# Decoder layer on 8 cores: the end of its quantized layer in another order and with other steps

## The chip, the cores and the metric

One Trainium2 chip, 8 cores. Each core computes one of the 8 sequences of the batch by the same program; nothing is exchanged between them. The metric is the device time of the slowest core in microseconds.

## The reference

The input of a core is x, 512 tokens by 512 features, float32. Three residual layers follow each other, each on a layer-normed x:

```python
x = x + attn(_layernorm(x), ...)            # RWKV mix: a recurrence over time, gated, times Wo
x = x + xattn(_layernorm(x), ctx_768, ...)  # 16 heads over 77 context tokens, then relu(o @ W1 + b1) @ W2 + b2
x = x + ffn(_layernorm(x), weight_q, weight_scale, bias)

amax = jnp.max(jnp.abs(x2d), axis=-1, keepdims=True)          # ffn, x2d = the normed x
x_scale = jnp.maximum(amax, EPS) / 127.0
x_q = jnp.clip(jnp.round(x2d / x_scale), -128, 127).astype(jnp.int8)
out = (x_q @ weight_q.T) * x_scale * weight_scale + bias      # int32 accumulation
```

Layer norm is (x - mean) / sqrt(var + 1e-5) with no weights. The change lies in the last layer, and in the adds just ahead of it.

## The kernel before

The program is written engine by engine. Each engine has one list of instructions in an order set by hand, and semaphores join the lists. There is no planner: an instruction runs when everything ahead of it on its engine has been issued and its waits are met. The 512 tokens are 4 tiles of 128 (g = 0 to 3; `LAST` is 3), and two tiles make a half. All but the last layer handles half 0 before half 1. Products in float32 accuracy take three matmuls each (high times high, low times high, high times low).

What runs around the change, for the second half (tiles 2 and 3):

- TensorE: `attend(1)`, the first layer of the MLP (`hidden`, lines 409 to 411), its second layer (`mlp(1, 0)` for tile 2, `mlp(1, 1)` for tile 3, lines 447 to 449), then the quantized layer. `mlp(1, 1)` makes its 512 output columns in two parts of 256, the first in `bank_r[1]`, the second in `bank_m[0]`. `quantized_transposes(g)` (line 460) turns a tile of rounded numbers by four transposes of 128x128 into PSUM, `linear(g)` (line 472) multiplies it with the int8 weights in bf16 by four accumulating matmuls of 512 columns (tile 3: twice four of 256 columns, into two banks). Tiles 0 and 1 are transposed within `hidden(1)`; their `linear(0)` and `linear(1)` stand behind `mlp(1, 1)`. `keep_clock(16)` (line 264) is 16 transposes whose result nobody reads, between `linear(2)` and the transposition of tile 3.
- VectorE, for each tile: `add_hidden` (tile 3: `add_last_hidden` in two column halves, line 705) adds the MLP's output to x; `bn_stats` and `bn_aggr` give mean and variance; `add_epsilon`; `center` subtracts the mean (line 717) and takes the largest magnitude (line 719); `quantize` makes the step from that maximum and 1/sqrt(var + eps) (lines 726, 728), its reciprocal (730), multiplies the normed tile by it and rounds by adding 1.5 * 2^23 (733), and subtracts that again, clips, and writes bf16 (736). At the end `scale_product` (742) multiplies a product by the step and the weight scale and `finish` (752) adds it to x.
- ScalarE: `scale_centered` (980) multiplies the centred tile by 1/sqrt(var + eps) into `normed`, `copy_quantized` (992) copies a transposed tile from PSUM to SBUF, `scale_product` (987) handles the products of tiles 0 and 1.
- GpSimd: `deviations` (1051) is (var + eps) ** -0.5, one column; `add_bias` (1146) adds the last bias to x; `weigh_product` (1151) multiplies the products of tiles 0 and 1 by the weight scale; the last adds of tile 0 (1214) and of the first half of tile 3 (1219).
- SyncE issues five stores in this order: tile 2, tile 1, tile 0, tile 3's columns 0 to 255, tile 3's columns 256 to 511. Each waits for its own add, and those behind wait with it.

The orders around the change:

```python
            mlp(1, 1)                    # TensorE
            linear(0)
            quantized_transposes(LAST - 1)
            linear(1)
            linear(LAST - 1)
            keep_clock(END_ROUNDS)
            quantized_transposes(LAST)
            linear(LAST)
```

Of the kernel before, what the change touches and what calls it, by code (L numbers as in the profile page):

```python
# [20 lines left out]
P = 128  # L21
# [29 lines left out]
ROUND = 1.5 * 2.0 ** 23  # L51
SCALE = float(HD) ** -0.5
# [26 lines left out]
def decoder(nc, a):  # L79
    with ExitStack() as ctx:  # L80
# [8 lines left out]
        neghalf, zero = sb("neghalf", [P, 1]), sb("zero", [P, 1])  # L89
# [28 lines left out]
        amax, qs, qr = sb("amax", [P, NS]), sb("qs", [P, NS]), sb("qr", [P, NS])  # L118
# [28 lines left out]
        bank_qt = [bank_s[:, s, 0:NC * P // 2].bitcast(BF16).rearrange("p (c n) -> p c n", c=NC) for s in range(SUB)]  # L147
        bank_x2 = (bank_r, bank_m)
# [4 lines left out]
        normed = [prob[:, s].rearrange("p h m -> p (h m)")[:, 0:C] for s in range(SUB)]  # L153

# [60 lines left out]
        centered, qm_ready = sem("centered"), sem("qm_ready")  # L215
# [8 lines left out]
        @block.sync  # L224
        def _(sp):
            for g in range(SUB):
                sp.dma_start(x[:, g], a["x"][g * P:(g + 1) * P, :]).then_inc(x_loaded[g], 16)
            sp.dma_start(columns[:], a["columns"]).then_inc(columns_loaded, 16)
            sp.dma_start(ctx_wk[:], a["ctx_wk"]).then_inc(ctx_loaded, 16)

            for d in range(NC):
                for m in (K, V, R):
                    sp.dma_start(w_mix[:, d, m], a["w_mix"][d, :, m]).then_inc(mix_loaded[m][d], 16)
                if d == 0:
                    for g in range(SUB, NS):
# [24 lines left out]
        def _(pe):  # L260
# [268 lines left out]
        def _(dve):  # L529
# [182 lines left out]

            def center(g):

                tokens, one = xn[:, g // SUB, g % SUB, :], slice(g, g + 1)
                dve.wait_ge(mv_ready, 2 * NS + g + 1)
                nc.vector.tensor_scalar(tokens, x[:, g, :], mv[:, 2, g, 0:1], None, ALU.subtract).then_inc(centered, 1)
# [3 lines left out]
            def quantize(g):  # L721

                tokens, one = normed[g % SUB], slice(g, g + 1)
# [5 lines left out]
                dve.wait_ge(qs_ready, g + 1)  # L729
                nc.vector.reciprocal(qr[:, one], qs[:, one]).then_inc(qr_ready, 1)  # L730
                dve.wait_ge(qr_ready, g + 1)
                dve.wait_ge(xn_ready, 2 * NS + g + 1)
                nc.vector.tensor_scalar(tokens, tokens, qr[:, one], ROUND, ALU.mult, ALU.add).then_inc(rounded, 1)
                need(dve, qt_full, g - SUB + 1)
                dve.wait_ge(rounded, g + 1)
                nc.vector.tensor_scalar(xq[:, g % SUB, :], tokens, ROUND, Q_MAX, ALU.subtract, ALU.min).then_inc(xq_ready, 1)

            def scale_product(g, n):
# [3 lines left out]
                nc.vector.scalar_tensor_tensor(out=xn[:, g // SUB, g % SUB, cols], in0=bank[:, cols], scalar=qs[:, g:g + 1],  # L742
                                               in1=qscale[:, cols], op0=ALU.mult, op1=ALU.mult).then_inc(acc_ready, 1)

            def finish(g, n):
                cols = bank_lin[g][n][1]
                dve.wait_ge(x2b_ready, g + 1)
# [4 lines left out]
                nc.vector.tensor_tensor(x[:, g, cols], x[:, g, cols], xn[:, g // SUB, g % SUB, cols], ALU.add  # L752
                                        ).then_inc(out_ready[g + n], 1)
# [77 lines left out]
            for g in range(SUB):  # L831
                quantize(g)
            add_hidden(LAST - 1)
# [3 lines left out]
            quantize(LAST - 1)  # L837
            add_last_hidden(1, bank_m[0])
# [3 lines left out]
            finish(LAST - 1, 0)  # L842
            finish(1, 0)
# [5 lines left out]
        def _(act):  # L849
# [122 lines left out]
            def scale_centered(g):  # L972


                tokens = xn[:, g // SUB, g % SUB, :]
                act.wait_ge(rstd_ready, 2 * NS + g + 1)
                act.wait_ge(centered, g + 1)
                act.wait_ge(pt_full, HALVES * PAIRS)
                need(act, xq_ready, g - SUB + 1)
                nc.scalar.activation(normed[g % SUB], tokens, ACT.Copy, scale=rstd[:, 2, g:g + 1]).then_inc(xn_ready, 1)  # L980
# [48 lines left out]
            for g in range(SUB):  # L1029
                scale_centered(g)  # L1030
# [4 lines left out]
            for g in range(SUB, NS):  # L1035
                if g == LAST - 1:
                    scale_centered(g)
                    scale_product(0)
                    copy_quantized(g)
                else:  # L1040
                    scale_centered(g)
                    scale_product(1)
                    copy_quantized(g)

        @block.gpsimd
        def _(pool):
# [96 lines left out]
            def add_bias(g, l, bias, ready):  # L1143

                pool.wait_ge(xn_ready, NS * l + g + 1)
                nc.gpsimd.tensor_tensor(x[:, g, :], x[:, g, :], bias[:], ALU.add).then_inc(ready, 1)

# [5 lines left out]
            for const, value in ((neghalf, -0.5), (zero, 0.0), (cap, BONUS_CAP), (ident, 0.0)):  # L1153
                nc.gpsimd.memset(const[:], value).then_inc(const_ready, 1)
# [55 lines left out]
            for g in range(SUB):  # L1210
# [6 lines left out]
            pool.wait_ge(x2b_ready, NS)  # L1217
            pool.wait_ge(acc_ready, 2)
            nc.gpsimd.tensor_tensor(x[:, LAST, cols], x[:, LAST, cols], xn[:, LAST // SUB, LAST % SUB, cols], ALU.add
# [40 lines left out]
```

## Time and profile before

| | |
|---|---|
| runs, median of 3 | 176.09 us (175.59 to 176.16) |
| the profiled execution | 176.09 us |
| its span, slowest core (core 4) | 174.1 us |
| spans of the cores | 172.3 to 174.1 us |
| granted TensorE clock, cores | 0.988 to 0.997 |
| busy share of the span, core 4 | TensorE 89%, VectorE 72%, GpSimd 60%, ScalarE 51% |

The 2.0 us between the profiled execution's own time and its span lie ahead of the first and behind the last instruction. Both are of the same execution, so a change in the span carries over to the time. A timeline row gives the start in us from the span's start and the duration; rows with xN merge N instructions and give the time from the first one's start to the last one's end. Matmuls are pipelined: a row's duration is longer than the distance to the next one's start.

### The profile page before, as it was taken

Reading aid. Unit: us, or ns where it says so; the run is one execution under the profiler, and the core shown is the slowest. Engines: PE = TensorE matmul, PEld = TensorE weight load, DVE = VectorE, ACT = ScalarE, POOL = GpSimd, SP = SyncE. Lnnn points to the kernel's source line nnn. Section 1 sums busy time; section 2 is a strip of 40 time slices with the busy share of each in tenths; the row PEclk is TensorE's granted clock in tenths of the full one; section 3 lists DMA queues with packets and bytes.
Section 4 is the critical chain, followed back from the end, with each engine's and each line's share of the span. In section 5 each row is a group of like instructions: output and inputs, shape, how many; then the busy total and the mean of one; then the engine's idle time right before and its main releaser. Section 6 shows DMA issues by size and latency. Waiting matters only on the chain.

```text
span 174.1 us, 2682 instructions; the slowest of 8 cores (172.3 to 174.1 us)
## 1 busy us (share of the span) xinstructions
PE 155.0 (89%) x921; PEld 127.1 (73%) x922; DVE 126.2 (72%) x223; ACT 88.6 (51%) x230; POOL 104.5 (60%) x121
## 2 busy tenths in 40 slices
PE   0459999999999989989979999988999999999960
PEld 0359888887864879954659759977887599989540
DVE  2680089999995799999799849977497191019894
ACT  8243366284872072685465779548705737601510
POOL 1380776989989984877257997603552065324491
PEclk9999999999999999999999999999999999999995
DMA  4899999950000000493100200000000000000005
GB/s 129 220 307 327 344 317 281 348 176 2 0 0 4 0 0 0 133 319 102 52 0 0 62 4 0 2 0 4 0 0 0 0 4 0 0 4 0 0 28 213
DMA packets 7452, 14.71 MB, mean 84 GB/s; under 512 B 656, under 2 KB 1424, under 8 KB 7440
## 3 DMA queue, kind: packets, MB, share of 16 engines
q1 hardware_dynamic: 7440, 14.56, 26.4%
q8 instruction: 7, 0.11, 0.3%
q14 instruction: 5, 0.04, 0.2%
HBM read 13.51 MB, written 1.05 MB: 84 GB/s over the span
## 4 chain that ended last, share of the span: by engine, by line
PE 49%; DVE 29%; issue 8%; ACT 5%; DMA 5%; POOL 1%; SPq 1%; DVEq 0%; POOLq 0%; ACTq 0%
PE bank_s L287 12%; DVE w_lo L627 5%; DMA ctx_wk<-in_ctx_wk 5%; PE bank_r L318 4%; PE bank_r L449 4%; PE bank_r L447 4%; PE bank_r L448 4%; PE bank_r L295 3%; PE bank_s L383 3%; PE bank_s L374 2%; DVE smax L656 2%; PE bank_m L409 2%; PE bank_m L411 2%; PE bank_m L410 2%; DVE sums L593 2%
## 5 line engine op out<-in xcount | busy, mean ns | idle before, releaser
L287 PE MATMUL bank_s<-xm,w_mix 128*128 128x256 f32 x192 | 44.4, 392 | 0.1
L287 PEld LDWEIGHTS bank_s<-xm,w_mix 128*128 128x128 f32 x192 | 37.7, 198 | 6.1 <-issue 0.5
L1140 POOL TENSOR_TENSOR h_lo<-ht,h_hi 128x512 fp32r<-128x512 f32 x8 | 11.0, 1382 | 15.3 <-ACT h_hi L970 15.1
L1051 POOL TENSOR_TENSOR rstd<-vareps,neghalf 128x1 f32<-128x1 f32 x12 | 7.7, 648 | 17.9 <-DVE vareps L532 17.9
L409 PE MATMUL bank_m<-oT_hi,w_hi 128*128 128x256 f32 x64 | 18.4, 287 | 0.0
L411 PE MATMUL bank_m<-oT_hi,w_lo 128*128 128x256 f32 x64 | 17.9, 280 | 0.0
L410 PE MATMUL bank_m<-oT_lo,w_hi 128*128 128x256 f32 x64 | 17.9, 279 | 0.0
L869 ACT ACTIVATE k<-bank_s 128x256 f32<-128x256 f32 x8 | 3.1, 384 | 25.1 <-DVE eb L579 25.1
L929 ACT ACTIVATE prob<-bank_s,offset 128x77 f32<-128x77 f32 x32 | 9.9, 342 | 8.2 <-DVE offset L660 8.2
L1126 POOL TENSOR_TENSOR w_lo<-w_raw,w_hi 128x512 fp32r<-128x512 f32 x8 | 11.7, 1481 | 1.9 <-ACT w_hi L892 1.2
L409 PEld LDWEIGHTS bank_m<-oT_hi,w_hi 128*128 128x128 f32 x64 | 12.0, 188 | 0.9 <-issue 0.8
L615 DVE RECIPROCAL den<-den 128x256 f32<-128x256 f32 x7 | 12.3, 1753 | 0.2
L410 PEld LDWEIGHTS bank_m<-oT_lo,w_hi 128*128 128x128 f32 x64 | 12.1, 188 | 0.0
L411 PEld LDWEIGHTS bank_m<-oT_hi,w_lo 128*128 128x128 f32 x64 | 12.0, 188 | 0.0
L449 PE MATMUL bank_r<-w_lo,h_hi 128*128 128x512 f32 (+1 forms) x32 | 11.7, 366 | 0.0
L447 PE MATMUL bank_r<-w_hi,h_hi 128*128 128x512 f32 (+1 forms) x32 | 11.7, 366 | 0.0
L448 PE MATMUL bank_r<-w_hi,h_lo 128*128 128x512 f32 (+1 forms) x32 | 11.7, 366 | 0.0
L942 ACT ACTIVATE probT<-bank_s 77x512 f32<-77x512 f32 x12 | 6.7, 589 | 8.1 <-PE bank_s L374 8.1
L698 DVE TENSOR_TENSOR x<-x,bank_r 128x512 f32<-128x512 f32 x3 | 2.1, 686 | 12.0 <-PE bank_r L449 12.0
L318 PE MATMUL bank_r<-wo,rw 128*128 128x512 f32 x24 | 10.6, 593 | 0.0
L1131 POOL TENSOR_TENSOR prob<-prob,sinv 128x616 f32<-128x616 f32 x4 | 6.1, 1524 | 6.3 <-DVE sinv L679 6.3
L541 DVE BATCH_NORM_STATS2 stats<-x 128x6 f32<-128x512 f32 x11 | 7.6, 691 | 2.6 <-DMA x<-in_x 2.4
(169 smaller groups left out, 432.1 us busy)
## 6 DMA issues: line engine op xcount, KB each, us to landing
w_raw<-in_xW SPq DMA_DIRECT2D x2, 2048.0 KB, 14.3
w_mix<-in_w_mix SPq DMA_DIRECT2D x12, 256.0 KB, 9.4
x<-in_x SPq DMA_DIRECT2D x4, 256.0 KB, 6.1
wo<-in_WoT SPq DMA_DIRECT2D x1, 1024.0 KB, 12.9
wq_raw<-in_xWq SPq DMA_DIRECT2D x1, 1024.0 KB, 15.8
ctx_wk<-in_ctx_wk SPq DMA_DIRECT2D x1, 883.5 KB, 8.3
wv<-in_xWv SPq DMA_DIRECT2D x1, 768.0 KB, 14.8
out<-x SPq DMA_DIRECT2D x3, 256.0 KB, 2.1
```

The source lines that it names most:

```text
L287: last = nc.tensor.matmul(bank_unit(m, n % 2), w_mix[:, d, m, c, :], xm[:, h, m, c, :], start=(c == 0), stop=(c == NC - 1))
L318: last = nc.tensor.matmul(bank_out[h][s][:], rw[:, h, d, r], wo[:, d, :], start=(d == 0), stop=(d == NC - 1))
L409: nc.tensor.matmul(out, w1_hi[:, c, cols], oT_hi[:, c, :], start=(c == 0), stop=False)
L410: nc.tensor.matmul(out, w1_hi[:, c, cols], oT_lo[:, c, :], start=False, stop=False)
L411: last = nc.tensor.matmul(out, w1_lo[:, c, cols], oT_hi[:, c, :], start=False, stop=(c == NC - 1))
L447: nc.tensor.matmul(bank[:, cols], h_hi[:, e, r], w2_hi[:, e, cols], start=(e == 0), stop=False)
L448: nc.tensor.matmul(bank[:, cols], h_lo[:, e, r], w2_hi[:, e, cols], start=False, stop=False)
L449: last = nc.tensor.matmul(bank[:, cols], h_hi[:, e, r], w2_lo[:, e, cols], start=False, stop=(e == NF - 1))
L615: nc.vector.reciprocal(inverse(n), den[:]).then_inc(inv_ready, 1)
L929: last = nc.scalar.activation(prob[:, s, head], bank_s[:, c, col:col + M], ACT.Exp, scale=SCALE, bias=offset[:, s, head:head + 1], accum_o ...
L1126: nc.gpsimd.tensor_tensor(w1_lo[:, i, cols], w1_raw[:, i, cols], w1_hi[:, i, cols].bitcast(F32), ALU.subtract).then_inc(w1_ready, 1)
L1140: nc.gpsimd.tensor_tensor(h_lo[:, 2 * i:2 * i + 2, :], ht[:, i % H_SLOTS], h_hi[:, 2 * i:2 * i + 2, :].bitcast(F32), ALU.subtract).then_in ...
```

## The change

- VectorE: the step is made from the centred tile's maximum alone, without 1/sqrt(var + eps), and the centred tile in `xn` is rounded; ScalarE's `scale_centered` goes. The factor of the product, which needs the root, is made later (`product_scale`).
- Tile 3: each half of its add gives the sum of its rows as an accumulator output; the mean comes from the two sums. Its variance comes from a square with accumulator on ScalarE. The rounded tile in float32 is transposed; the subtraction, the clip and the conversion to bf16 read the transposed tile from PSUM (`last_quantized`, in two halves), in place of ScalarE's copy.
- TensorE: `linear(0)` and `linear(1)` stand ahead of `mlp(1, 0)`. Tile 3's product is made half by half of the contraction.
- Tiles 0 and 1 are finished ahead of tile 2's add, GpSimd's `weigh_product` moves ahead of tile 2's `deviations`; the last add of tile 2 goes to GpSimd, that of tile 0 to VectorE. Tile 3's bias is added into another buffer, in two halves. The stores go out in order of tiles.

```diff
+Q_FLOOR = Q_EPS * LN_EPS ** 0.5
...
+        bank_last_qt = bank_s[:, LAST % SUB, :], bank_r[SUB - 1]
...
+        last_x2b = xn[:, 0, 0, :]
...
-            for g, n in ((2, 0), (1, 0), (0, 0), (LAST, 0), (LAST, 1)):
+            for g, n in ((0, 0), (1, 0), (2, 0), (LAST, 0), (LAST, 1)):
...
+                if g == LAST:
+                    pe.wait_ge(rounded, NS)
+                    pe.wait_ge(qt_copied, g - SUB + 1)
+                    for c in range(NC):
+                        last = nc.tensor.transpose(bank_last_qt[c // 2][:, c % 2 * P:(c % 2 + 1) * P], normed[s][:, c * P:(c + 1) * P], ident[:])
+                        if c % 2:
+                            last.then_inc(qt_full, 1)
+                    return
...
+                if g == LAST:
+                    for i in range(2):
+                        pe.wait_ge(halves_copied, i + 1)
+                        for bank, cols in bank_lin[g]:
+                            for c in range(2 * i, 2 * i + 2):
+                                last = nc.tensor.matmul(bank[:, cols], xqT[:, s, c, :], wint[:, c, cols],
+                                                        start=(c == 0), stop=(c == NC - 1))
+                            if i == 1:
+                                last.then_inc(lin_full, 1)
+                    return
...
+            for g in range(SUB):
+                linear(g)
             mlp(1, 0)
             mlp(1, 1)
 
-            linear(0)
             quantized_transposes(LAST - 1)
-            linear(1)
             linear(LAST - 1)
             keep_clock(END_ROUNDS)
             quantized_transposes(LAST)
...
-                nc.vector.tensor_tensor(x[:, LAST, cols], x[:, LAST, cols], bank[:, cols], ALU.add).then_inc(x2_ready, 1)
-                dve.wait_ge(x2_ready, NS + i)
-                nc.vector.bn_stats(last_stats[:, i, :], x[:, LAST, cols]).then_inc(stats_ready, 1)
-                if i == 1:
-                    dve.wait_ge(stats_ready, 3 * NS + 1)
-                    nc.vector.bn_aggr(mv[:, 2, LAST, :], last_stats[:]).then_inc(mv_ready, 1)
-                    add_epsilon(2, LAST)
+                nc.vector.scalar_tensor_tensor(out=x[:, LAST, cols], in0=x[:, LAST, cols], scalar=0.0, in1=bank[:, cols],
+                                               op0=ALU.add, op1=ALU.add, accum_out=last_sums[:, i:i + 1]).then_inc(x2_ready, 1)
...
+                if g == LAST:
+                    dve.wait_ge(x2_ready, NS + 1)
+                    nc.vector.tensor_scalar(last_mean[:], last_sums[:, 0:1], last_sums[:, 1:2], 1.0 / C, ALU.add, ALU.mult
+                                            ).then_inc(mean_ready, 1)
...
             def quantize(g):
...
+                nc.vector.tensor_scalar(step[:, one], amax[:, one], Q_FLOOR, 1.0 / Q_MAX, ALU.max, ALU.mult).then_inc(step_ready, 1)
+                dve.wait_ge(step_ready, g + 1)
+                nc.vector.reciprocal(qr[:, one], step[:, one]).then_inc(qr_ready, 1)
...
+                nc.vector.tensor_scalar(normed[g % SUB], tokens, qr[:, one], ROUND, ALU.mult, ALU.add).then_inc(rounded, 1)
+                if g == LAST:
+                    return
...
+            def last_quantized(i):
+
+                dve.wait_ge(qt_full, LAST + i + 1)
+                dve.wait_ge(lin_full, LAST - SUB + 1)
+                nc.vector.tensor_scalar(xqT[:, LAST % SUB, 2 * i:2 * i + 2, :], bank_last_qt[i][:, COLS[0]].rearrange(
+                    "p (c n) -> p c n", c=2), ROUND, Q_MAX, ALU.subtract, ALU.min).then_inc(halves_copied, 1)
...
             for g in range(SUB):
                 quantize(g)
+            for g in range(SUB):
+                product_scale(g)
+            for g in range(SUB):
+                finish(g, 0)
             add_hidden(LAST - 1)
             statistics(2, LAST - 1)
             center(LAST - 1)
             add_last_hidden(0, bank_r[SUB - 1])
             quantize(LAST - 1)
+            product_scale(LAST - 1)
             add_last_hidden(1, bank_m[0])
             center(LAST)
             quantize(LAST)
             scale_product(LAST - 1, 0)
-            finish(LAST - 1, 0)
-            finish(1, 0)
+            for n in range(2):
+                last_quantized(n)
+            product_scale(LAST)
             for n in range(2):
                 scale_product(LAST, n)
             finish(LAST, 1)
...
+            def square_last():
+
+                act.wait_ge(centered, NS)
+                act.wait_ge(av_done, HALVES * PAIRS)
+                nc.scalar.activation(vals[:], xn[:, LAST // SUB, LAST % SUB, :], ACT.Square, accum_out=last_squares[:]
+                                     ).then_inc(squares_ready, 1)
+                act.wait_ge(squares_ready, 1)
+                act.wait_ge(const_ready, 5)
+                nc.scalar.activation(vareps[:, 2, LAST:NS], last_squares[:], ACT.Identity, bias=lneps[:], scale=1.0 / C
+                                     ).then_inc(vareps_ready, 1)
...
             rectify(1, range(2, 4))
-            for g in range(SUB, NS):
-                if g == LAST - 1:
-                    scale_centered(g)
-                    scale_product(0)
-                    copy_quantized(g)
-                else:
-                    scale_centered(g)
-                    scale_product(1)
-                    copy_quantized(g)
+            for g in range(SUB):
+                scale_product(g)
+            copy_quantized(LAST - 1)
+            square_last()
...
             split_h(1, range(4))
+            for g in range(SUB):
+                weigh_product(g)
             deviations(2, LAST - 1)
             add_bias(LAST - 1, 2, qbias, x2b_ready)
+            bias_last(0)
             deviations(2, LAST)
-            for g in range(SUB):
-                weigh_product(g)
-            add_bias(LAST, 2, qbias, x2b_ready)
-            pool.wait_ge(product_weighed, 1)
-            nc.gpsimd.tensor_tensor(x[:, 0, :], x[:, 0, :], xn[:, 0, 0, :], ALU.add).then_inc(out_ready[0], 1)
+            bias_last(1)
+            pool.wait_ge(acc_ready, 1)
+            pool.wait_ge(x2b_ready, LAST)
+            nc.gpsimd.tensor_tensor(x[:, LAST - 1, :], x[:, LAST - 1, :], xn[:, 1, 0, :], ALU.add).then_inc(out_ready[LAST - 1], 1)
```

`bias_last(i)` is the bias add of one column half of tile 3 into `last_x2b`; its second half waits for tile 3's rounding as well. `product_scale(g)` holds the two one-column instructions of lines 726 and 728. A one-column memset (`lneps`) is added to GpSimd's start. In `finish`, tile 3's second half reads its product from the PSUM bank in which `scale_product` left it.

## Rows read from the trace of the kernel before

**Rows 1.** The page's head: span of the profiled execution.
```profile
span 174.1 us, 2682 instructions; the slowest of 8 cores (172.3 to 174.1 us)
```

**Rows 2.** Busy time by stretch, core 4: us (and instructions) of each engine, PEclk, DMA.
```profile
150.30:161.70 11.40, 11.40 (x74) 10.29 (x75) 5.18 (x13) 2.19 (x4) 3.62 (x4) 1.00 0.01 1
...
162.00:168.00 6.00, 4.85 (x35) 3.07 (x33) 5.51 (x13) 3.07 (x5) 4.61 (x5) 1.00 0.00 0
```

**Rows 3.** Timeline of TensorE, last 13 us: start, duration, engine, line, what.
```profile
161.43 0.28 PE L449 MATMUL bank_m<-w_lo,h_hi 128*128 128x256 f32 x1
...
163.95 1.02 PE L472 MATMUL bank_r<-wint,xqT 128*128 128x512 bf16 x4 [0.27 <-ACT xqT L992]
164.81 1.91 PE L264 MATMUL bank_s<-ident 128*128 128x128 f32 x16
166.97 0.40 PE L460 MATMUL bank_s<-identb,xq 128*128 128x128 bf16 x4 [0.25 <-DVE xq L736]
168.05 0.61 PE L472 MATMUL bank_m<-wint,xqT 128*128 128x256 bf16 x4 [0.69 <-ACT xqT L992]
```

**Rows 4.** Timeline of VectorE, last 18 us.
```profile
156.10 0.69 DVE L698 TENSOR_TENSOR x<-x,bank_r 128x512 f32<-128x512 f32 x1 [11.72 <-PE bank_r L449]
...
161.82 0.42 DVE L705 TENSOR_TENSOR x<-x,bank_m 128x256 f32<-128x256 f32 x1 [0.16 <-PE bank_m L449]
...
163.06 0.48 DVE L717 TENSOR_SCALAR xn<-x,mv 128x512 f32<-128x512 f32 x1
163.57 0.69 DVE L719 TENSOR_REDUCE amax<-xn 128x1 f32<-128x512 f32 x1
...
164.54 0.15 DVE L728 TENSOR_SCALAR qs<-qs 128x1 f32<-128x1 f32 x1
...
164.92 0.54 DVE L733 TENSOR_SCALAR prob<-prob,qr 128x512 f32<-128x512 f32 x1
165.57 1.34 DVE L736 TENSOR_SCALAR xq<-prob 128x512 bf16<-128x512 f32 x1
166.83 0.74 DVE L742 SCALAR_TENSOR_TENSOR xn<-bank_r,qs,qscale 128x512 f32<-128x512 f32 x1
167.67 2.58 DVE L752 TENSOR_TENSOR x<-x,xn 128x512 f32<-128x512 f32 x2
170.17 0.47 DVE L742 SCALAR_TENSOR_TENSOR xn<-bank_m,qs,qscale 128x256 f32<-128x256 f32 x1
...
171.14 0.65 DVE L752 TENSOR_TENSOR x<-x,xn 128x256 f32<-128x256 f32 x1
```

**Rows 5.** VectorE's second rounding (line 736): its four instructions, ns min/median/max.
```profile
L736 DVE TENSOR_SCALAR xq<-prob x4: 427/884/1401, 141.5 to 165.6; 128x512 bf16<-128x512 f32 x4
```

**Rows 6.** Timeline of GpSimd, last 22 us.
```profile
152.13 1.28 POOL L1140 TENSOR_TENSOR h_lo<-ht,h_hi 128x512 fp32r<-128x512 f32 x1 [1.51 <-ACT h_hi L970]
...
163.22 0.73 POOL L1051 TENSOR_TENSOR rstd<-vareps,neghalf 128x1 f32<-128x1 f32 x1 [2.37 <-DVE vareps L532]
...
165.35 1.27 POOL L1151 TENSOR_TENSOR xn<-xn,qscale 128x512 f32<-128x512 f32 x1 [0.17 <-ACT xn L987]
...
167.99 1.71 POOL L1214 TENSOR_TENSOR x<-x,xn 128x512 f32<-128x512 f32 x1
170.79 0.73 POOL L1219 TENSOR_TENSOR x<-x,xn 128x256 f32<-128x256 f32 x1 [1.09 <-DVE xn L742]
```

**Rows 7.** Timeline of ScalarE: its first instruction, an accumulator's read, the end.
```profile
0.73 1.28 ACT L996 ACT_TABLE_LOAD   x1 [0.73 <-PEq L1253]
...
124.88 0.23 ACT L929 ACTIVATION_READ_ACCUMULATOR prob<-bank_s,offset 128x1 f32 x1
...
163.98 0.72 ACT L980 ACTIVATE prob<-xn,rstd 128x512 f32<-128x512 f32 x1 [0.17 <-POOL rstd L1051]
```

**Rows 8.** Timeline of SyncE: the five stores, merged; then line 256, ns min/median/max of an issue.
```profile
168.61 3.77 SPq L256 DMA_DIRECT2D out<-x  x5
...
L256 SPq DMA_DIRECT2D out<-x x5: 332/348/458, 168.6 to 171.9; - x5
```

More of the change, by code:

```diff
@@ L117, in decoder @@
         offset = sb("offset", [P, SUB, H])
-        amax, qs, qr = sb("amax", [P, NS]), sb("qs", [P, NS]), sb("qr", [P, NS])
+        amax, qs, qr, step = sb("amax", [P, NS]), sb("qs", [P, NS]), sb("qr", [P, NS]), sb("step", [P, NS])
+        last_sums, last_mean, last_squares = sb("last_sums", [P, 2]), sb("last_mean", [P, 1]), sb("last_squares", [P, 1])
         (w2_raw,), (w2_lo, oT_hi, oT_lo), (w_mix,) = overlay(
@@ L721, in quantize, with product_scale @@
             def quantize(g):
-                tokens, one = normed[g % SUB], slice(g, g + 1)
+                tokens, one = xn[:, g // SUB, g % SUB, :], slice(g, g + 1)
+                dve.wait_ge(amax_ready, g + 1)
+                nc.vector.tensor_scalar(step[:, one], amax[:, one], Q_FLOOR, 1.0 / Q_MAX, ALU.max, ALU.mult).then_inc(step_ready, 1)
+                dve.wait_ge(step_ready, g + 1)
+                nc.vector.reciprocal(qr[:, one], step[:, one]).then_inc(qr_ready, 1)
+                dve.wait_ge(qr_ready, g + 1)
+                if g == 0:
+                    dve.wait_ge(pt_full, HALVES * PAIRS)
+                nc.vector.tensor_scalar(normed[g % SUB], tokens, qr[:, one], ROUND, ALU.mult, ALU.add).then_inc(rounded, 1)
+                if g == LAST:
+                    return
+                need(dve, qt_full, g - SUB + 1)
+                dve.wait_ge(rounded, g + 1)
+                nc.vector.tensor_scalar(xq[:, g % SUB, :], normed[g % SUB], ROUND, Q_MAX, ALU.subtract, ALU.min).then_inc(xq_ready, 1)
+            def last_quantized(i):
[3 more added lines that the diff above has]
+                    "p (c n) -> p c n", c=2), ROUND, Q_MAX, ALU.subtract, ALU.min).then_inc(halves_copied, 1)
+            def product_scale(g):
+                one = slice(g, g + 1)
                 dve.wait_ge(amax_ready, g + 1)
@@ L728, in quantize @@
                 nc.vector.tensor_scalar(qs[:, one], qs[:, one], 1.0 / Q_MAX, None, ALU.mult).then_inc(qs_ready, 1)
[L729 to L736, printed above, removed]
             def scale_product(g, n):
@@ L741, in scale_product @@
                 dve.wait_ge(lin_full, g + n + 1)
-                nc.vector.scalar_tensor_tensor(out=xn[:, g // SUB, g % SUB, cols], in0=bank[:, cols], scalar=qs[:, g:g + 1],
+                dve.wait_ge(qs_ready, g + 1)
+                out = bank[:, cols] if g + n == NS else xn[:, g // SUB, g % SUB, cols]
+                nc.vector.scalar_tensor_tensor(out=out, in0=bank[:, cols], scalar=qs[:, g:g + 1],
                                                in1=qscale[:, cols], op0=ALU.mult, op1=ALU.mult).then_inc(acc_ready, 1)
             def finish(g, n):
-                cols = bank_lin[g][n][1]
-                dve.wait_ge(x2b_ready, g + 1)
+                bank, cols = bank_lin[g][n]
+                weighed = bank[:, cols] if g + n == NS else xn[:, g // SUB, g % SUB, cols]
+                dve.wait_ge(x2b_ready, NS + 1 if g == LAST else g + 1)
                 if g < SUB:
@@ L751, in finish @@
                     dve.wait_ge(acc_ready, g - SUB + n + 1)
-                nc.vector.tensor_tensor(x[:, g, cols], x[:, g, cols], xn[:, g // SUB, g % SUB, cols], ALU.add
-                                        ).then_inc(out_ready[g + n], 1)
+                base = last_x2b[:, cols] if g == LAST else x[:, g, cols]
+                nc.vector.tensor_tensor(x[:, g, cols], base, weighed, ALU.add).then_inc(out_ready[g + n], 1)
             nc.vector.memset(pp[:, :, 0:1], MIN_P).then_inc(init_ready, 1)
@@ L1143, in add_bias, with bias_last @@
             def add_bias(g, l, bias, ready):
-                pool.wait_ge(xn_ready, NS * l + g + 1)
+                if l == 1:
+                    pool.wait_ge(xn_ready, NS + g + 1)
+                else:
+                    pool.wait_ge(centered, g + 1)
                 nc.gpsimd.tensor_tensor(x[:, g, :], x[:, g, :], bias[:], ALU.add).then_inc(ready, 1)
+            def bias_last(i):
+                cols = COLS[i]
+                pool.wait_ge(x2_ready, NS + i)
+                if i == 1:
+                    pool.wait_ge(rounded, NS)
+                nc.gpsimd.tensor_tensor(last_x2b[:, cols], x[:, LAST, cols], qbias[:, cols], ALU.add).then_inc(x2b_ready, 1)
             def weigh_product(g):
@@ L1151, in weigh_product @@
                 nc.gpsimd.tensor_tensor(xn[:, 0, g, :], xn[:, 0, g, :], qscale[:], ALU.mult).then_inc(product_weighed, 1)
-            for const, value in ((neghalf, -0.5), (zero, 0.0), (cap, BONUS_CAP), (ident, 0.0)):
+            for const, value in ((neghalf, -0.5), (zero, 0.0), (cap, BONUS_CAP), (ident, 0.0), (lneps, LN_EPS)):
                 nc.gpsimd.memset(const[:], value).then_inc(const_ready, 1)
@@ L1206, in _ @@
             split_h(1, range(4))
+            for g in range(SUB):
+                weigh_product(g)
             deviations(2, LAST - 1)
             add_bias(LAST - 1, 2, qbias, x2b_ready)
+            bias_last(0)
             deviations(2, LAST)
-            for g in range(SUB):
-                weigh_product(g)
-            add_bias(LAST, 2, qbias, x2b_ready)
-            pool.wait_ge(product_weighed, 1)
-            nc.gpsimd.tensor_tensor(x[:, 0, :], x[:, 0, :], xn[:, 0, 0, :], ALU.add).then_inc(out_ready[0], 1)
+            bias_last(1)
+            pool.wait_ge(acc_ready, 1)
+            pool.wait_ge(x2b_ready, LAST)
+            nc.gpsimd.tensor_tensor(x[:, LAST - 1, :], x[:, LAST - 1, :], xn[:, 1, 0, :], ALU.add).then_inc(out_ready[LAST - 1], 1)
             cols = bank_lin[LAST][0][1]
-            pool.wait_ge(x2b_ready, NS)
+            pool.wait_ge(x2b_ready, NS + 1)
             pool.wait_ge(acc_ready, 2)
-            nc.gpsimd.tensor_tensor(x[:, LAST, cols], x[:, LAST, cols], xn[:, LAST // SUB, LAST % SUB, cols], ALU.add
+            nc.gpsimd.tensor_tensor(x[:, LAST, cols], last_x2b[:, cols], xn[:, LAST // SUB, LAST % SUB, cols], ALU.add
                                     ).then_inc(out_ready[LAST], 1)
```

21 lines of the change are left out of this document (9 added, 12 removed).

## The prediction

> **What bounds the kernel now.** I read the busy time by stretch first, then the timelines of the engines backwards from the last store. From 150.3 to 161.7 us, the MLP of the second half, TensorE is busy for all of the 11.40 us [rows 2]: what is put in there is paid in full. Behind the last matmul of the MLP (161.43 [rows 3]) 12.7 of the 174.1 us are left [rows 1], a chain through all engines. VectorE adds the last half at 161.82 and is through with its first rounding of tile 3 at 165.46 [rows 4]. The second rounding takes 1.34 where its shortest took 0.43 [rows 4, 5]. It started 0.22 after a GpSimd add (165.35 to 166.62) and ended 0.29 behind it [rows 6]: VectorE was held until GpSimd was done. TensorE waits 0.25 for that, then 0.69 for ScalarE's copy, and begins the last product at 168.05 [rows 3]. VectorE takes it up only at 170.17, because the last adds of tiles 2 and 1 hold it for 2.58, beside a GpSimd add of 1.71 [rows 4, 6]. The last add ends at 171.79 [rows 4], the last store is issued by 172.38 [rows 8] (168.61 + 3.77), and 1.7 us later it has landed. TensorE's clock is at its upper level (2.4 GHz) until 168 [rows 2].
>
> **The change, term by term.** All times are on the span's clock of core 4.
>
> *Products of tiles 0 and 1 ahead of the MLP's second layer.* Four matmuls of 512 columns lie 0.86 apart (163.95 to 164.81 [rows 3]), so eight are 1.72. No gap covers them [rows 2]: the MLP and everything that waits for it come **1.72 later**. The last half's add starts at 161.82 + 1.72 = 163.54. The transposed tiles have been there for microseconds, and the last `h_lo` (153.41 [rows 6]) is wanted only in the last quarter of `mlp(1, 0)`, hence no new wait.
>
> *Tiles 0 and 1 finished early.* GpSimd weighs the two products behind its last `h_lo`: 153.4 to 156.0 at 1.27 each [rows 6]. VectorE's add of tile 0 is held until then and, as the second add of before ended 0.55 behind GpSimd's (169.70 to 170.25 [rows 4, 6]), ends at 156.5; tile 1's ends near 157.2. Tile 2's add is due at 156.10 + 1.72 = 157.82 [rows 4]. So both cost nothing, with 0.6 us to spare; without that cover they'd cost up to 2.58 [rows 4]. Their two stores leave the tail too. ScalarE's and GpSimd's work for them leaves it with them. The new one-column memset at GpSimd's start stands ahead of the identity matrix, which is wanted only once x is loaded and normalized: nothing.
>
> *Step without the root.* `scale_centered` (0.72 on ScalarE [rows 7]) goes for all four tiles. For tiles 0 and 1 it lay beside `hidden(1)`, for which TensorE's order stays the same: nothing. GpSimd's bias adds of these tiles only start earlier.
>
> *Tile 2.* On VectorE its add starts at 157.82; the first half's add of tile 3 loses its `bn_stats`. Behind them stand the two roundings, beside `add_bias` (512 columns) and `bias_last(0)` (256, 0.73 [rows 6]) on GpSimd. Each rounding, held as above, ends 0.3 behind a GpSimd add: 162.1 and 163.2. Then `product_scale`, twice 0.15 [rows 4], to 163.5. That is just where the last half's add is due, and just where TensorE, free of the MLP at 163.3, wants the rounded tile: I charge **0.1**, transposition from 163.4. From there to the product it takes 1.08 (166.97 to 168.05 [rows 3]): product at 164.5, `keep_clock` at 165.4. Those 16 transposes take 1.91, less the 0.16 by which a matmul's row overlaps the next (1.02 against 0.86 [rows 3]): TensorE can't turn to tile 3 before **167.15**.
>
> *Tile 3 on VectorE.* From 163.54: add with sum 0.42 and the sum's read (not in the trace for VectorE; between nothing and the 0.23 of ScalarE's read [rows 7]; I take 0.05), mean, step and reciprocal 0.15 each (one column), subtraction 0.48, maximum 0.69, rounding 0.54 [rows 4], with 0.03 between instructions: rounded at 166.4. That is 2.85 us where it was 3.64 (161.82 to 165.46). But TensorE is in `keep_clock` until 167.15, so this saving is **worth nothing**, and the unknown read (0.46 for two) costs nothing either: 0.75 us of slack cover it.
>
> *Transposition, second rounding, product.* Two transposes are through near 167.5. `last_quantized` reads 256 columns from PSUM: no row shows this form. Its ends are 0.24 (half of the 0.48 for 512 columns from SBUF) and 0.47; I take 0.42, the add of 256 columns from PSUM, to which it is nearest [rows 4]. The halves are ready at 168.0 and 168.4; eight matmuls of 256 columns follow 0.11 apart, the first bank is full at 168.9. `product_scale` (168.4 to 168.8) hides there. Before, the product began at 168.05 and was full at 168.7 (0.61 [rows 3]): TensorE is *later* than before by 0.2. The gain comes from VectorE being free.
>
> *The last adds.* `scale_product` starts at 169.0 in place of 170.17. The last add followed 0.97 behind it [rows 4]: 169.97. From PSUM I give it 0.42 where it had 0.65: done at 170.4 against 171.79. GpSimd's half started 0.62 behind `scale_product` and took 0.73 [rows 4, 6]: 170.35, with tile 2's add done by 169.3 (1.28 to 1.71 [rows 6] from 167.6). SyncE can issue the first half's store at 170.45 and must end that (0.35 [rows 8]) before the last: issued by 171.3 against 172.38, **1.1 earlier**. Two full stores fewer are on their way beside it: between nothing and 0.3; I take 0.1.
>
> Sum: 1.72 and 0.1 paid, 3.0 won back behind the MLP, 1.2 less in the span: 172.9 (the times above hold both payments). The profiled execution of 176.09 is also the median of the three runs, so the forecast is 176.09 - 1.2 = **174.9**.
>
> Whether that 0.42 holds is where a page speaks. By the Trainium skill (VectorE: DVE Perf Modes, "Why PSUM operands drop a tier") a PSUM operand rules out the mode that takes both SBUF read ports for one tensor, and float32 from PSUM goes one element per cycle; by its table 120 + 256 cycles are an estimate of 0.39 us. No run here shows that form; by it the first rival below is unlikely.
>
> **The rivals.**
>
> *1. GpSimd holds `last_quantized` (176.1, chance 0.10).* A one-source rounding was held by a GpSimd add [rows 4 to 6]. Tile 2's add stands on GpSimd from 167.6 to 168.9, just there. If the PSUM form is held as well, the first half ends at 169.2, not 168.0: 1.2 lost. Against it: `scale_product` from PSUM started at 166.83 beside GpSimd and took 0.74, and 0.47 at 170.17 [rows 4]. It would be no change.
>
> *2. Slower: the same hold on tile 2 as well (176.8, 0.07).* The two roundings of tile 2 could be held for as long as the worst pair of before, whose second took 1.40 [rows 5], some 0.7 more than I charge. That delay has no cover at all, since tile 3's add and `keep_clock` both stand behind it. With rival 1: 174.9 + 1.2 + 0.7 = 176.8. From 1.7 us beyond my charge on the change is slower.
>
> *3. Slower: ScalarE's function tables (176.6, 0.05).* `Square` is new. If it and `Identity` behind it each need a table, that is twice 1.28 [rows 7], in front of `deviations` (0.73), behind which `bias_last(1)`, tile 2's add and the last half's add are queued on GpSimd. From tile 3 centred (164.7): Square 0.95 with its read, 0.2, loads 2.56, root 0.8: 169.2. Then 0.73, 1.3 and 0.73 end at 172.0, and the last store is 1.7 later than forecast. One load (1.28) would cost some 0.4, because 0.8 of it is slack. For it: nothing but the one load at the start is known of tables. By the Trainium skill (ScalarE: Activation LUTs, "What ACT_TABLE_LOAD costs") a load is about 2.7 us, which would give 179.5; the row's 1.28 decides.
>
> *4. TensorE is not the limit (174.1, 0.08).* If tile 2 gets through sooner or the 16 transposes overlap more than the rows tell, tile 3 goes by VectorE's 166.4, up to 0.75 earlier.
>
> **How the numbers follow.** Forecast 0.70, rivals 1 to 4 0.10, 0.07, 0.05, 0.08. A measurement of this kernel can tell about 0.3%, 0.5 us, from no change. Faster by more: the forecast and rival 4, 0.78. Same: rival 1 and 0.03 of rival 3 (one load, or two partly covered), 0.13. Slower: rival 2 and the rest of rival 3, 0.09. The forecast's own range is 174.4 to 175.5 (0.3 for the stores, 0.3 each way for tile 2, 0.2 for `last_quantized`). Down to 174.1 and up to 176.2 it takes in rivals 4 and 1.
>
> **What the profile after should show.** The last half's add near 163.5; tiles 0 and 1 added before 157.8; no idle time on TensorE from 150.3 to 163.3; `keep_clock` ending near 167.3 with the transposition of tile 3 right behind it, rounded 0.7 us earlier; `last_quantized` at about 0.42 each; `scale_product` of tile 3 at 169.0; the last two issues back to back. Wrong would be: `last_quantized` over 1 us (rival 1), tile 2's roundings ending after 163.5 (2), a table load in the tail (3), TensorE waiting for tile 3's rounding (4).

## The result and the profile after

| | before | after |
|---|---|---|
| median, 20 runs each | 176.16 us | 175.57 us |
| ratio, 95% interval | | 0.9965 (0.995 to 0.998) |
| profiled execution, span of its slowest core | 176.09, 174.1 us | 175.28, 173.5 us |

The change gains 0.6 us, 0.35%. Forecast were 1.2 us and 174.9 us, with a range of 174.4 to 175.5: the direction is right, the size is half.

The page of the kernel after, its head and the busy times; GpSimd has 123 instructions on record where it had 121:

```profile
span 173.5 us, 2685 instructions; the slowest of 8 cores (172.0 to 173.5 us)
...
PE 155.7 (90%) x922; PEld 127.8 (74%) x922; DVE 123.1 (71%) x227; ACT 86.3 (50%) x228; POOL 103.7 (60%) x123
```

TensorE's timeline on core 1, the slowest, which answers to [rows 3]:

```profile
163.19 0.28 PE L457 MATMUL bank_m<-w_lo,h_hi 128*128 128x256 f32 x1
163.31 0.40 PE L476 MATMUL bank_s<-identb,xq 128*128 128x128 bf16 x4
164.49 1.02 PE L498 MATMUL bank_r<-wint,xqT 128*128 128x512 bf16 x4 [0.78 <-ACT xqT L1047]
165.35 1.91 PE L272 MATMUL bank_s<-ident 128*128 128x128 f32 x16
167.09 0.38 PE L469 MATMUL bank_s<-ident,prob 128*128 128x128 f32 x2
...
168.00 0.39 PE L490 MATMUL bank_m<-wint,xqT 128*128 128x256 bf16 x2 [0.30 <-DVE xqT L771]
```

The MLP ends at 163.19 + 0.12, `keep_clock` starts at 165.35 (165.4 was worked out), and the transposition of tile 3 stands right behind it at 167.09, where TensorE had waited for VectorE before.

VectorE's timeline, same core, which answers to [rows 4]:

```profile
154.75 2.29 DVE L801 TENSOR_TENSOR x<-x,xn 128x512 f32<-128x512 f32 x2 [11.88 <-POOL xn L1210]
157.86 0.69 DVE L724 TENSOR_TENSOR x<-x,bank_r 128x512 f32<-128x512 f32 x1 [0.81 <-PE bank_r L457]
...
162.12 0.77 DVE L765 TENSOR_SCALAR xq<-prob 128x512 bf16<-128x512 f32 x1
...
163.58 0.42 DVE L731 SCALAR_TENSOR_TENSOR x<-x,bank_m 128x256 f32<-128x256 f32 x1 [0.38 <-PE bank_m L457]
163.93 0.08 DVE L731 DVE_READ_ACCUMULATOR x<-x,bank_m 128x1 f32 x1
...
165.92 0.49 DVE L760 TENSOR_SCALAR prob<-xn,qr 128x512 f32<-128x512 f32 x1
...
167.51 0.42 DVE L771 TENSOR_SCALAR xqT<-bank_s 128x256 bf16<-128x256 f32 x1 [0.45 <-PE bank_s L469]
167.86 0.42 DVE L771 TENSOR_SCALAR xqT<-bank_r 128x256 bf16<-128x256 f32 x1
...
168.86 0.48 DVE L789 SCALAR_TENSOR_TENSOR xn<-bank_m,qs,qscale 128x256 f32<-128x256 f32 x1 [0.28 <-PE bank_m L490]
...
169.85 0.42 DVE L801 TENSOR_TENSOR x<-xn,bank_s 128x256 f32<-128x256 f32 x1
```

The reader should see six things. The adds of tiles 0 and 1 end at 157.04, 0.8 before tile 2's add. The second rounding of tile 2 takes 0.77 and ends 0.29 behind a GpSimd add (161.68 + 0.92 in its timeline below), as a held one did before. The last half's add starts at 163.58 (163.54 forecast); the sum's read is a row of its own, 0.08. Tile 3 is rounded at 166.41, 0.68 before TensorE takes it. The two halves of `last_quantized` take 0.42 each, beside a GpSimd add. Its last add ends at 170.27 (170.4 forecast).

GpSimd's timeline, which answers to [rows 6]: tile 2's add (167.25) lies over both halves of `last_quantized` and doesn't hold them.

```profile
153.36 2.54 POOL L1210 TENSOR_TENSOR xn<-xn,qscale 128x512 f32<-128x512 f32 x2
...
161.68 0.92 POOL L1205 TENSOR_TENSOR xn<-x,qbias 128x256 f32<-128x256 f32 x1
...
167.25 1.27 POOL L1275 TENSOR_TENSOR x<-x,xn 128x512 f32<-128x512 f32 x1
169.49 0.73 POOL L1280 TENSOR_TENSOR x<-xn 128x256 f32<-128x256 f32 x1 [0.98 <-DVE xn L789]
```

So up to the last add the forecast holds. What differs stands behind it. In each of the 8 cores I take three times from the timelines: the start of the last half's add (A), the end of VectorE's last add (B), the end of the span (C). The theories A, B and C in the expectations are other things.

| mean of 8 cores, lowest to highest | before | forecast | after |
|---|---|---|---|
| first matmul of `hidden(1)` to A | 23.45 (23.40 to 23.49) | 25.17 | 25.26 (25.24 to 25.34) |
| A to B | 9.97 (9.97 to 9.97) | 6.86 | 6.69 (6.69 to 6.70) |
| B to C | 2.45 (2.31 to 2.58) | 2.5 | 3.24 (3.15 to 3.32) |

1.81 paid, 3.28 won back, and then 0.79 lost: 0.68 less in all, where the medians differ by 0.59. The forecast's 2.5 for B to C was worked out on core 4, which had 2.31 before, so it held a loss of 0.2. That part came: the issue of the last store ends 0.79 behind B and not 0.59, since it queues behind the other half's. SyncE's row on core 1 (the five issues, merged) puts its end at 171.06:

```profile
156.47 14.59 SPq L264 DMA_DIRECT2D out<-x  x5
```

The remaining 0.6 was not forecast. It passes between that issue and the end: 2.46 instead of 1.86. The stretches behind the last add, first before, core 4 (PEclk, DMA share and GB/s are the last three columns):

```profile
172.50:173.00 0.50, 0.00 (x0) 0.00 (x0) 0.00 (x0) 0.00 (x0) 0.00 (x0) 0.50 0.81 281
173.00:173.50 0.50, 0.00 (x0) 0.00 (x0) 0.00 (x0) 0.00 (x0) 0.00 (x0) 0.50 0.60 207
173.50:174.00 0.50, 0.00 (x0) 0.00 (x0) 0.00 (x0) 0.00 (x0) 0.00 (x0) 0.50 0.00 0
```

Then after, core 1:

```profile
171.00:171.50 0.50, 0.00 (x0) 0.00 (x0) 0.00 (x0) 0.00 (x0) 0.00 (x0) 1.00 0.67 229
171.50:172.00 0.50, 0.00 (x0) 0.00 (x0) 0.00 (x0) 0.00 (x0) 0.00 (x0) 1.00 0.76 270
172.00:172.50 0.50, 0.00 (x0) 0.00 (x0) 0.00 (x0) 0.00 (x0) 0.00 (x0) 1.00 0.11 33
172.50:173.00 0.50, 0.00 (x0) 0.00 (x0) 0.00 (x0) 0.00 (x0) 0.00 (x0) 1.00 0.02 8
```

Before, the data flow at 207 GB/s or more and then stop. After, they flow at 229 and 270 GB/s from 171.0 to 172.0; then, for some 0.7 us more, at 33 and 8 GB/s. The DMA share of 0.11 there is that of 1.8 of the 16 engines: a few packets are late. Among the stores there is one packet of another queue, as the traffic from 171.50 to 171.75 shows:

```profile
DMA packets 65, 0.07 MB, mean 275 GB/s; under 512 B 5, under 2 KB 64, under 8 KB 64
## 3 DMA queue, kind: packets, MB, share of 16 engines
q1 hardware_dynamic: 64, 0.06, 68.0%
q14 instruction: 1, 0.01, 8.6%
```

It is an instruction fetch of 8 KB. On all 8 cores this queue's last packet comes 1.0 to 1.3 us behind B. In the kernel before it comes 1.5 to 1.9 us *behind* the end of the span. What it costs, and whose it is, the experiments tell.

### The profile page after: what moved, and what is told of

The parts are those of the page before. It is cut to its first block, busy times and chain, and to the rows that moved or that the text cites. A ratio compares the mean times of both kernels' runs of the same rounds, so it can differ in the third digit from the quotient of the medians.

```text
span 173.5 us, 2685 instructions; the slowest of 8 cores (172.0 to 173.5 us)
## 1 busy us (share of the span) xinstructions
PE 155.7 (90%) x922; PEld 127.8 (74%) x922; DVE 123.1 (71%) x227; ACT 86.3 (50%) x228; POOL 103.7 (60%) x123
## 4 chain that ended last, share of the span: by engine, by line
PE 53%; DVE 25%; issue 8%; ACT 5%; DMA 5%; POOL 1%; SPq 1%; DVEq 0%; POOLq 0%; ACTq 0%
PE bank_s L295 12%; DVE w_lo L653 5%; DMA ctx_wk<-in_ctx_wk 5%; PE bank_r L326 4%; PE bank_r L457 4%; PE bank_r L455 4%; PE bank_r L456 4%; PE bank_r L303 3%; PE bank_s L391 3%; PE bank_s L382 2%; PE bank_m L417 2%; DVE smax L682 2%; PE bank_m L418 2%; PE bank_m L419 2%; DVE sums L619 2%
## 5 line engine op out<-in xcount | busy, mean ns | idle before, releaser
L801 DVE TENSOR_TENSOR x<-x,xn 128x512 f32<-128x512 f32 x2 | 2.3, 1186 | 11.9 <-POOL xn L1210 11.9
```

## The experiments

Each kernel ran beside the kernel before on the same chip. Ratios carry about 0.3% either way, so I decide by A, B and C of the 8 cores of the profiled execution, which vary by hundredths between A and B. Executions start A at slightly different times (means of 160.8 to 161.2 us for kernels of the same list of work), so spans themselves are compared only roughly.

**The changed kernel again**

> The changed kernel once more, as the reference point on this chip. Both theories: ratio to before 0.995 to 0.998; from the last half's add to the end of the span about 9.9 us, of which about 3.2 lie behind the end of the last add (2.4 in the kernel before).

0.9988 (0.9963 to 1.0014). A to B 6.69, B to C 3.26 (2.94 to 3.43).

**Only the products of tiles 0 and 1 moved**, from the kernel before:

```diff
+            for g in range(SUB):
+                linear(g)
             mlp(1, 0)
             mlp(1, 1)
-            linear(0)
             quantized_transposes(LAST - 1)
-            linear(1)
             linear(LAST - 1)
```

> The kernel before with linear(0) and linear(1) alone moved ahead of the MLP's second layer. Theory A (paid in full, and before the tail was set by VectorE and GpSimd, not by these products): last half's add 1.75 to 1.85 us later, the tail behind it (12.4 us to the end of the span) shorter by under 0.3: about 1.5 us slower than before, 177.7. Rival (the tail was held by TensorE's and ScalarE's share of tiles 0 and 1): the tail shortens by 1 us or more, under 0.8 us slower.

1.0097 (1.0063 to 1.013). From the first matmul of `hidden(1)` to A 25.19, 1.74 more than before; A to B 9.96, B to C 2.46, neither changed. The payment is 1.7 us and by itself buys nothing: these products on TensorE were not what held the tail of before.

**The stores in the old order**

```diff
-            for g, n in ((0, 0), (1, 0), (2, 0), (LAST, 0), (LAST, 1)):
+            for g, n in ((2, 0), (1, 0), (0, 0), (LAST, 0), (LAST, 1)):
```

> The changed kernel with the stores issued in the order of before (tiles 2, 1, 0, then tile 3's halves), so that the stores of tiles 0 and 1 are in flight ahead of the last two. Theory A (a store into queues that stand idle lands later than one behind others): the time from the end of the last add to the end of the span falls from 3.2 to about 2.5 us, the kernel is some 0.6 us faster than the changed one. Theory B (the longer end belongs to the last add or the doubled issue): it stays at 3.2. Theory C (the stores share bandwidth, so fewer in flight is better, as I had forecast): it grows to over 3.5.

0.9994 (0.9968 to 1.002). B to C 3.48 (3.26 to 4.03), so theory A of that run, queues that stand idle, is wrong. Two more stores in flight cost some 0.2, less than C said. B's number, 3.2, is the nearest, but its cause, the last add or the doubled issue, is not what the padding below shows.

**No keep_clock, and 9 rounds of it**

```diff
-START_ROUNDS, MIX_ROUNDS, END_ROUNDS = 0, 0, 16
+START_ROUNDS, MIX_ROUNDS, END_ROUNDS = 0, 0, 0
```

> The changed kernel without the 16 transposes of keep_clock. Theory A (they are what holds TensorE from tile 3): its transposition starts when VectorE has rounded, about 2.85 us behind the last half's add in place of 3.5, and the end comes 0.6 to 0.7 us sooner, as long as the granted clock stays at 1.00. Rival: the clock falls to its lower level in the gap of 1.0 us and the last eight matmuls take twice as long, some 0.9 us lost: no gain or slightly slower.

0.9977 (0.9951 to 1.0003). A to B is 6.15 on six cores, 0.54 less: the 16 transposes are what holds tile 3. Cores 2 and 6 need 6.8 to 6.9. Core 2 in stretches of 1 us, then one row of core 0:

```profile
166.00:167.00 1.00, 0.42 (x3) 0.42 (x4) 0.96 (x3) 0.00 (x0) 0.88 (x2) 0.92 0.00 0
167.00:168.00 1.00, 0.91 (x6) 0.39 (x4) 1.00 (x4) 0.00 (x0) 1.00 (x2) 0.50 0.00 0
168.00:169.00 1.00, 1.00 (x6) 0.75 (x5) 0.24 (x2) 0.00 (x0) 0.62 (x1) 0.50 0.00 0
```

```profile
167.00:168.00 1.00, 0.82 (x8) 0.49 (x5) 0.68 (x4) 0.00 (x0) 0.82 (x1) 1.00 0.00 0
```

On core 2 the granted clock fell to 0.50, the lower level (1.2 GHz), as tile 3's transposes and products began; core 0, with the same work, kept 1.00. As the metric is the slowest core's, the gain is gone where one core falls. Here that was 2 of 8 cores (means of 0.98); in the seven executions behind the ratio it was 7 of 56.

> The changed kernel with 9 rounds of keep_clock in place of 16. With none, six cores of eight gained 0.55 us from the last half's add to the last add and two, whose granted clock fell, lost 0.15. Theory (the transposes both bind and keep the clock): with 9, which end as VectorE has rounded, all eight cores gain 0.5 to 0.6 us, none falls to a mean clock of 0.98. Rival (the clock does not depend on them): one or two cores still show 0.98.

0.9985 (0.9965 to 1.0004). A to B 6.14 to 6.16 on all 8 cores, no core below a mean clock of 0.997. B to C 3.54, with 4.06 and 4.39 on two cores, where the change has 3.24: that takes back 0.3 of the 0.54 on average and more on the slowest cores.

**Padding: which list does the fetch belong to?** One-column memsets at the start of an engine's list, where it waits for x. They shift everything behind them by so many places and leave no work out. The changed kernel gets 12 on VectorE or 12 on GpSimd (shown here); the kernel before gets 5 on VectorE and 4 on GpSimd:

```diff
+            for i in range(12):
+                nc.gpsimd.memset(padding[:, 16 + i:17 + i], 0.0)
             for g in range(SUB):
                 deviations(0, g)
```

> The changed kernel with 12 one-column memsets on VectorE at its start, where it waits for x. In the changed kernel an instruction fetch of 8 KB (queue 14) runs about 1.2 us behind VectorE's last add, in the middle of the last stores, and one of the 16 DMA engines brings up the rest of the store some 0.6 us late; in the kernel before that fetch came 1.4 us behind the end of the span. Theory A (it is VectorE's fetch, bound to a place in its list of instructions): the fetch moves 12 instructions ahead, to about 5 us before the last add ends, out of the stores, and the time from the last add to the end of the span falls from 3.2 to about 2.6 us. Theory B (GpSimd's fetch): nothing changes here. Theory C (the fetch is not what delays the last store): the fetch moves, the 3.2 us stay.

1.0028 (1.0003 to 1.0054). The fetch stays among the last stores, 1.0 to 1.4 us behind B; B to C 3.62 (2.96 to 4.71). It is not VectorE's. The run is slower than the change, and A to B is the same 6.69: B to C is longer, and why it is longer with the fetch at the same place is not shown.

> The same with 12 memsets on GpSimd ahead of its first deviations. Theory A (VectorE's fetch): the fetch stays in the last stores, 3.2 us to the end of the span. Theory B (GpSimd's): it moves 12 instructions ahead, 10 us or more before the end, and 2.6 us remain. Theory C: the fetch moves, or not, and the 3.2 us stay.

0.9933 (0.991 to 0.9956), 1.2 us less than the kernel before. B to C 2.60 (2.53 to 2.64) on all 8 cores: theory B. The fetch now comes near 133 us and none lies in the last 20 us. The traffic from 130 to 136 us on core 6, and the stretches behind the last store's issue:

```profile
DMA packets 1, 0.01 MB, mean 1 GB/s; under 512 B 0, under 2 KB 0, under 8 KB 0
## 3 DMA queue, kind: packets, MB, share of 16 engines
q14 instruction: 1, 0.01, 0.3%
```

```profile
171.50:172.00 0.50, 0.00 (x0) 0.00 (x0) 0.00 (x0) 0.00 (x0) 0.00 (x0) 1.00 0.80 264
172.00:172.50 0.50, 0.00 (x0) 0.00 (x0) 0.00 (x0) 0.00 (x0) 0.00 (x0) 1.00 0.77 260
172.50:173.00 0.50, 0.00 (x0) 0.00 (x0) 0.00 (x0) 0.00 (x0) 0.00 (x0) 1.00 0.00 0
```

The slow packets are gone: 264, 260, nothing. A to B stays 6.69, so of what I time behind A only the landing has changed.

> The kernel before with 5 memsets on VectorE and 4 on GpSimd at the start, so that both lists are as long as in the changed kernel. Theories A and B: a fetch now falls into the last stores here too, and the 2.4 us from the last add to the end of the span grow; with four stores in flight that engine has more to bring up, so to 2.8 to 3.2 us, 0.4 to 0.8 slower. Theory C: 2.4 us as before.

1.0119 (1.0084 to 1.0153). A to B 9.97, as ever; B to C 3.65 (3.14 to 4.53), where it was 2.45. The kernel before gets the same loss without any of the change, and more of it than I expected: 1.2 us on average, 2.1 on core 5, its slowest. Core 5:

```profile
173.00:173.50 0.50, 0.00 (x0) 0.00 (x0) 0.00 (x0) 0.00 (x0) 0.00 (x0) 0.68 0.72 244
173.50:174.00 0.50, 0.00 (x0) 0.00 (x0) 0.00 (x0) 0.00 (x0) 0.00 (x0) 0.50 0.00 0
...
174.50:175.00 0.50, 0.00 (x0) 0.00 (x0) 0.00 (x0) 0.00 (x0) 0.00 (x0) 0.50 0.02 8
175.00:175.50 0.50, 0.00 (x0) 0.00 (x0) 0.00 (x0) 0.00 (x0) 0.00 (x0) 0.50 0.07 23
```

Nothing moves for about 1 us, then the rest of a store trickles in at 8 to 23 GB/s.

> The kernel before with 12 memsets on GpSimd at the start. Theory (padding helps only where a fetch falls among the last stores): GpSimd's third fetch comes 10 us or more ahead of the end, 9.97 us from the last half's add to the last add and 2.4 from there to the end of the span as before: no change, 1.000. Rival (the memsets bring or cost something of their own): a change of over 0.3%.

0.9995 (0.9977 to 1.0013). A to B 9.97, B to C 2.49, the fetch near 140 us. The padding brings nothing of its own.

Over all profiled executions, seven have the fetch 0.8 to 2.0 us behind B: B to C is 2.94 or more on each of their 56 cores. Seven have it elsewhere: 2.78 or less on each of theirs.

**Is the shorter chain on VectorE worth nothing?** Padded on GpSimd, 16 rounds, the mean of tile 3 taken from `bn_stats` again:

```diff
-                nc.vector.scalar_tensor_tensor(..., accum_out=last_sums[:, i:i + 1]).then_inc(x2_ready, 1)
+                nc.vector.tensor_tensor(x[:, LAST, cols], x[:, LAST, cols], bank[:, cols], ALU.add).then_inc(x2_ready, 1)
+                dve.wait_ge(x2_ready, NS + i)
+                nc.vector.bn_stats(last_stats[:, i, :], x[:, LAST, cols]).then_inc(stats_ready, 1)
+                if i == 1:
+                    dve.wait_ge(stats_ready, 3 * NS + 1)
+                    nc.vector.bn_aggr(mv[:, 2, LAST, :], last_stats[:]).then_inc(mv_ready, 1)
```

> The changed kernel with the 12 memsets on GpSimd (16 rounds), but with tile 3's mean from bn_stats and bn_aggr as before, not from the sums of the adds. Theory (TensorE's keep_clock covers 0.75 us of VectorE): VectorE has rounded about 0.4 us later, its slack falls to some 0.2, and from the last half's add to the last add it is 6.69 us as in the changed kernel: 0.993. Rival (VectorE's chain sets the time): 7.1 us, 0.4 us slower than the padding alone.

0.9915 (0.9887 to 0.9943). A to B 6.69 to 6.70: no cost. VectorE's timeline on core 2, then TensorE's:

```profile
164.44 0.42 DVE L732 TENSOR_TENSOR x<-x,bank_m 128x256 f32<-128x256 f32 x1
...
165.36 0.21 DVE L737 BATCH_NORM_AGGREGATE mv<-last_stats 128x2 f32<-128x12 f32 x1
...
167.23 0.49 DVE L762 TENSOR_SCALAR prob<-xn,qr 128x512 f32<-128x512 f32 x1
...
170.72 0.42 DVE L803 TENSOR_TENSOR x<-xn,bank_s 128x256 f32<-128x256 f32 x1
```

```profile
166.22 1.91 PE L273 MATMUL bank_s<-ident 128*128 128x128 f32 x16
167.96 0.38 PE L470 MATMUL bank_s<-ident,prob 128*128 128x128 f32 x2
```

Rounded at 167.72, taken at 167.96: 0.24 of slack are left of 0.68. The saving by the sums of the adds, 0.44, was covered, as forecast.

**Versions that beat the kernel before and the change**

The 12 memsets on GpSimd and 9 rounds of `keep_clock` together:

> The changed kernel with the 12 memsets on GpSimd and 9 rounds of keep_clock. Theory (both effects are separate and add up): 6.15 us from the last half's add to the last add (0.54 less than the changed kernel), 2.6 from there to the end of the span: ratio to before 0.990, where the padding alone gave 0.9933. Rival (a shorter stretch of TensorE lets the clock fall on some core, and the slowest core decides): as the padding alone.

0.9903 (0.9875 to 0.9931), median 174.48 us. A to B 6.15 to 6.16, B to C 2.60, no mean clock under 0.999 in the profiled execution. The interval overlaps that of the padding alone (0.9933); that the 9 rounds gain is shown by A to B, 0.54 less on every core. Core 3, TensorE and then VectorE: the transposition now begins 0.05 behind the rounding, which ends at 166.81.

```profile
165.74 1.15 PE L273 MATMUL bank_s<-ident 128*128 128x128 f32 x9
166.86 0.44 PE L470 MATMUL bank_s<-ident,prob 128*128 128x128 f32 x2
```

```profile
166.32 0.49 DVE L761 TENSOR_SCALAR prob<-xn,qr 128x512 f32<-128x512 f32 x1
...
169.71 0.42 DVE L802 TENSOR_TENSOR x<-xn,bank_s 128x256 f32<-128x256 f32 x1
```

The same, with the last store issued by ScalarE in place of SyncE:

```diff
-            for g, n in (..., (LAST, 0), (LAST, 1)):
+            for g, n in (..., (LAST, 0)):
...
             square_last()
+            act.wait_ge(out_ready[LAST + 1], 1)
+            act.dma_start(a["out"][LAST * P:NS * P, COLS[1]], x[:, LAST, COLS[1]]).then_inc(out_stored, 16)
```

> The same, with the last store issued by ScalarE's queue and not by SyncE's, where it stands behind the issue of the other half. Theory (the two issues in a row cost 0.2 to 0.35 us of the end): from the last add to the end 2.3 us in place of 2.6, ratio 0.988 to 0.989. Rival (an issue from that queue has its own price, or the landing of the other half ends last anyway): 2.6 or more.

0.9884 (0.9859 to 0.991), median 174.21 us. SyncE's last issue now ends 0.30 behind B, B to C is 2.52 (2.47 to 2.58). Only 0.08 came of the 0.3 expected, and its interval overlaps that of the kernel above: the second queue can't be called a gain. Both beat the change (0.9965) clear of their intervals.

## Why the size was missed

- *Products of tiles 0 and 1 ahead:* 1.72 forecast, 1.74 with that part alone, 1.81 in the whole. Right.
- *Tiles 0 and 1 finished early:* hidden, with 0.8 us to spare where 0.6 was forecast. Right.
- *Tile 2:* its second rounding ended at 162.89, not 163.2. TensorE had its tile in time, and the 0.1 charged was not due.
- *Tile 3 on VectorE, 2.85 us:* 2.83 (163.58 to 166.41), 0.81 less than the 3.64 before. `keep_clock` covers 0.68 of that, so it is worth next to nothing. It is shown from both sides: 0.44 us put back cost nothing, and fewer rounds gained 0.54.
- *`last_quantized` at 0.42:* 0.42, started beside a GpSimd add. Rival 1 didn't come about. By the Trainium skill (VectorE: DVE Perf Modes, "Why PSUM operands drop a tier") float32 from PSUM goes one element a cycle, for which the prediction's estimate by its table was 0.39 us. The rows agree, at 0.42. That it isn't held by GpSimd is shown by the rows alone.
- *The last adds:* done 6.69 behind the last half's add against 6.86. Right within 0.2.
- *SyncE's issues and the landing:* this is the step that failed. "Issued by 171.3 against 172.38" held (7.48 us behind A in place of 10.56, 0.3 better than worked out), but I let the landing take what it had taken before, less 0.1 for stores that would be gone. It took 0.6 more (2.46 in place of 1.86). With 0.6 more in place of 0.1 less, the sum of 1.2 less becomes 0.5 less; A, B and C give 0.68, since A to B was 0.17 better. The fetch accounts for the miss: without it the landing takes 1.82 (2.60 less 0.78), and with the padding the kernel is the forecast 1.2 us faster than before. The two stores fewer beside it brought next to nothing, 1.82 against 1.86.
- *What the landing met:* the change made GpSimd's list a few instructions longer, and its last fetch, which had come behind the end of the program, came among the last stores. I had read the queues of the profile for their bytes and not for when the seven and five instruction packets of queues 8 and 14 ran. By the Trainium skill (Runtime: NRT & Kernel Launch, "Instruction fetch mechanics") a sequencer fetches its next block through a DMA queue of its own, and the cost of that is mostly hidden. For the engine that fetches the trace agrees on the cost: GpSimd's last add starts 0.63 behind `scale_product` (0.62 forecast). On the queue it does not: queue 14 has two packets at 36 to 39 us, and 12 memsets on VectorE moved one of them to 32 to 35 us, as 12 on GpSimd did (33 to 35), so it serves more than one engine. The data beside the fetch pay: B to C is 2.60 without it and 3.24 with it.
- *Rival 2:* the held roundings cost less than forecast. *Rival 3:* no table load in the tail; Square and its read took 0.73. *Rival 4:* TensorE was the limit by 0.68. None of them came about, and none of them was the one that was missing.
- *A name:* the GpSimd operation at 165.35 that the prediction calls an add is the product with the weight scale (line 1151 [rows 6]). The times read from it are right.

The first theory of `e1_stores_late` was wrong, and the last store on a queue of its own brought 0.08 of the 0.3 expected; why is not shown. Left open: why data beside one packet of 8 KB stand still for up to 1 us; why B to C varies from 2.9 to 4.7 with the fetch at about the same place; and whether the 4 places on GpSimd alone would do it in the kernel before, since both lists were padded there.

## What to carry to other kernels

Behind the last add a kernel still has a stretch of its own: look at it in windows of 0.5 us, and see whether the data of the last store end at full rate or trickle. When an edit changes the length of any engine's list, see where the instruction packets of the DMA queues land; one-column instructions at an idle start can move one out of the way. And a saving behind filler work (16 transposes that keep the clock) is worth nothing until the filler is cut to fit: in the profiled executions, cut to 9 it kept the clock on every core, and cut to 0 it lost it on two of eight.

## What the hardware showed unexpectedly

An instruction fetch of 8 KB on queue 14 among the last stores made them end 0.6 us later on average and up to 2 us on single cores (B to C up to 4.7 against 2.6), although the DMA engines were busy for only 0.67 to 0.76 of that time. The read of an accumulator that follows an add with a sum is a row of its own: 0.08 us on VectorE, 0.19 to 0.23 on ScalarE. Without `keep_clock`, with the same program and about the same gap on TensorE, the granted clock fell on two cores and stayed at 1.00 on six.
